# Conditioned adapter kernel: two stores move from ACT's queue into SP's, behind the twelfth and fourteenth load of Wdu

## The chip, the cores and the metric

The kernel runs on one core of one Trainium2 chip. The metric is the device time of one execution in microseconds, median of the runs. All arithmetic is float32. One core has TensorE (PE), VectorE (DVE), ScalarE (ACT), GpSimd (POOL) and SyncE (SP); transfers between HBM and SBUF are carried by 16 DMA engines. Here SP and ACT issue all transfers, each into a hardware queue of its own: q1 in the profile is SP's, q10 is ACT's. Each of the 16 DMA engines serves both queues.

## What is computed

An adapter layer whose two weight matrices differ for each of 16 batches. Small corrections are generated from a condition vector, added to base weights, and used as a down projection with relu and an up projection around a residual:

```python
B, L, DIM, BN, H = 16, 512, 512, 128, 128
dWd = ((h_lang @ Wdd.T + bdd) * 0.1).reshape(B, BN, D)
dWu = ((h_lang @ Wdu.T + bdu) * 0.1).reshape(B, D, BN)
down = relu(einsum('bld,bnd->bln', x, Wd + dWd) + bd)
up   = einsum('bln,bdn->bld', down, Wu + dWu) + bu
return x + up
```

Wdd and Wdu are 65536 x 128 each, 33.5 MB each in float32. x and the result are 16 x 512 x 512, 16.8 MB each.

## The kernel before

Everything of x stays in SBUF, transposed (features on the partitions), in four chunks of 128 features; the result is written over it in place. The 16 batches are cut in three groups of 6, 6 and 4. SBUF tile `x_sb` also lends its space to the tiles of Wdd before x arrives.

1. Wdd phase: 16 products `gen_wdd(p)` (L198), each followed on DVE by a transpose (L291) and a scaled add into `neck` (L298).
2. Down phase: `down` (L219) makes 128 matmuls, interleaved with the last Wdd products and with the first five products of Wdu, and ACT applies relu (L358).
3. Up phase: for each of four chunks c of the output, 16 outputs (one per batch) in four pieces of four (`ups`, L231, 8 matmul instructions a piece); each piece is followed by one more product of Wdu (`gen_wdu(m)`, L209, 16 matmul instructions) as long as there is one. The matmuls of L231 are 128 in all.

Wdu comes in 16 loads of 2048 KB, numbered m = 0 to 15, into a ring of three buffers (`RING = 3`). Load m is issued by SP (L133) as soon as product m - 3 is done (semaphore `generated`), because it overwrites that buffer; product m waits for load m. So from a load's issue to the product that needs it there are three pieces of the up phase less one product.

A store (L118) waits for `out_ready` to reach the number of outputs it covers. There are 14: `store(eng, c, g, b, n)` writes n batches of chunk c, group g. Before the change ACT issues nine of them after its 16 relus, among them (0, 0) and (0, 1), the groups of six batches of chunk 0, 1536 KB each. SP issues five after its last load. Nothing overwrites `x_sb` after that, so nothing but the last line of ACT (L372, which waits for all 14) waits for a store.

```python
def load_wdu(m):
    if m >= RING:
        sp.wait_ge(generated, PAIRS + m - RING + 1)
    sp.dma_start(ring[:, m % RING, :], wdu[m]).then_inc(wdu_loaded[m % RING], 16)
```

Of the kernel before, what the change touches and what calls it, by code (L numbers as in the profile page):

```python
# [23 lines left out]
RING = 3  # L24
# [11 lines left out]
def build(nc, wdd, wdu, bases, small, x, out):  # L36
# [4 lines left out]
    with ExitStack() as ctx:  # L41
# [51 lines left out]
        def x_at(g, c, b, n):  # L93

            at = ((FIRST[g] * DCH) + c * GROUP[g] + b) * SEQ
            return x_sb[:, at:at + n * SEQ]
# [6 lines left out]
        def wdd_slot(k):  # L103
            at = SLOT_OF[k] * 4 * TILE
            return x_sb[:, at:at + 4 * TILE]
# [8 lines left out]
        def store(eng, c, g, b, n):  # L114
            eng.wait_ge(out_ready, c * BATCH + FIRST[g] + b + n)
            at = (c * BATCH + FIRST[g]) * P * SEQ
            here = out[at:at + GROUP[g] * P * SEQ].rearrange("(p b l) -> p b l", p=P, b=GROUP[g])
            eng.dma_start(here[:, b:b + n, :], x_at(g, c, b, n).rearrange("p (b l) -> p b l", b=n))\  # L118
                .then_inc(out_stored, 16)

        def loads_and_stores(sp):
            def load_x(g, c, n):

                at = (FIRST[g] * DCH + c * GROUP[g]) * SEQ * P
                size = n * GROUP[g] * SEQ
                sp.dma_start(x_sb[:, at // P:at // P + size],
                             x[at:at + P * size].rearrange("(p n) -> p n", p=P)).then_inc(x_loaded[g][c], 16)
# [7 lines that stand above are left out]
            def load_wdd(k):  # L135

                at = k * 4 * TILE * P
                sp.dma_start(wdd_slot(k), wdd[at:at + 4 * TILE * P].rearrange("(p n) -> p n", p=P))\  # L138
                    .then_inc(wdd_loaded[SLOT_OF[k]], 16)

            def load_wdd_end(e):

                at = (PAIRS - 2 + e) * 2 * TILE * P
                sp.dma_start(ring[:, e, :], wdd[at:at + 2 * TILE * P].rearrange("(p n) -> p n", p=P))\
                    .then_inc(wdd_end_loaded[e], 16)

            sp.dma_start(raw[:, 0:2, :], bases[0]).then_inc(bases_loaded, 16)  # L147
            for k in range(SLOTS):
                load_wdd(k)
            for k in range(SLOTS, 6):  # L150

                sp.wait_ge(generated, 2 * (k - 3) + 2)
                load_wdd(k)
            load_x(0, 0, 2)
            sp.wait_ge(generated, 8)
            load_wdd(6)

            sp.wait_ge(generated, 10)
            load_x(0, 2, 1)
            load_wdd_end(0)  # L160
            load_wdd_end(1)
            load_x(0, 3, 1)
            sp.wait_ge(generated, 12)
            load_x(1, 0, 1)
            load_x(1, 1, 1)

            sp.wait_ge(generated, PAIRS - 1)
            load_wdu(0)
            load_x(1, 2, 2)
            sp.wait_ge(generated, PAIRS)  # L170
            load_wdu(1)
            load_x(2, 0, 2)
            load_wdu(2)
            load_x(2, 2, 2)
            for m in range(3, PAIRS):
                load_wdu(m)

            store(sp, 0, 2, 0, 4)
            store(sp, 1, 0, 0, 6)
            store(sp, 1, 1, 0, 6)  # L180
            store(sp, 1, 2, 0, 4)
            store(sp, 2, 0, 0, 6)
# [167 lines left out]
        def activations_and_stores(act):  # L350
            act.dma_start(small_sb[:, :], small).then_inc(small_loaded, 16)
            act.wait_ge(small_loaded, 16)

            act.wait_ge(generated, PAIRS - 1)
            act.dma_start(raw[:, 2:4, :], bases[1]).then_inc(up_bases_loaded, 16)
            def relu(b):
                act.wait_ge(down_done, b + 1)
                nc.scalar.activation(neck[:, b, :], main_ps[b % MAIN_BANKS][:, :], ACT.Relu, bias=bd_col)\  # L358
                    .then_inc(relu_done, 1)

            for b in range(BATCH):
                relu(b)
            store(act, 0, 0, 0, 6)
            store(act, 0, 1, 0, 6)
            store(act, 2, 1, 0, 6)
            store(act, 2, 2, 0, 4)
            store(act, 3, 0, 0, 6)
            store(act, 3, 1, 0, 3)
            store(act, 3, 1, 3, 3)
            store(act, 3, 2, 0, 2)  # L370
            store(act, 3, 2, 2, 2)
            act.wait_ge(out_stored, 16 * 14)  # L372

        loads_and_stores(nc.sync)
        products(nc.tensor)
        weights_and_sums(nc.vector)
        activations_and_stores(nc.scalar)


# [47 lines left out]
```

## Time and profile before

| | us |
|---|---|
| time, median of 3 runs | 243.1 (243.03 to 244.51) |
| profiled execution, its own time | 243.72 |
| its span, first to last instruction | 242.3 |
| PE busy | 189.3 (78%) |
| DVE busy | 101.9 (42%) |
| ACT busy | 12.3 (5%) |
| DMA moved | 101.89 MB: 85.00 read, 16.78 written |

The span is what the profile's times count from; the profiled execution's own time is 1.4 us more than it. Busy time of an engine counts its instructions, not the issuing of DMAs. The DMA share of a stretch is the mean busy share of the 16 DMA engines, and GB/s what they moved in it; the share can read a little over 1 since packets are counted by their recorded durations. "us to landing" of a DMA is from its issue to the arrival of its semaphore.

### The profile page before, as it was taken

What the parts mean: (1) busy time and instruction counts of PE and PEld (TensorE: products, weight loads), DVE (VectorE), ACT (ScalarE), POOL (GpSimd) and SP (SyncE); (2) the same over time, 40 slices, a digit from 0 to 9 for tenths busy, and PEclk for the clock granted to TensorE, in tenths of its full rate; (3) what the DMA queues carried; (4) which work ended last, traced back from release to release, by engine and by line L of the source; (5) the groups of instructions that cost most, each with busy time, mean ns of one, the idle gap of its engine ahead of it and who ended that gap; (6) DMA issues with size and microseconds to landing.
All of it is one profiled execution on the core that took longest, in us unless ns stands there. A gap on an engine that the chain in (4) does not pass through costs nothing.

```text
span 242.3 us, 1835 instructions
## 1 busy us (share of the span) xinstructions
PE 189.3 (78%) x768; PEld 72.4 (30%) x768; DVE 101.9 (42%) x130; ACT 12.3 (5%) x17; POOL 0.2 (0%) x4
## 2 busy tenths in 40 slices
PE   0062845829369998799699999999989999997970
PEld 0010211202114332344243433333344543334640
DVE  1005415133250052300200222587777887877880
ACT  0000000000000002230033012100000000000000
POOL 0000000000000000000000000000000000000000
PEclk9999767576977999999979999999999999999997
DMA  7999999999999999999999999999999999999997
GB/s 271 433 433 433 433 433 433 430 433 433 413 453 433 417 425 419 422 431 433 430 430 430 425 427 421 422 422 385 433 429 429 433 430 433 420 423 433 425 423 310
DMA packets 7207, 101.89 MB, mean 421 GB/s; under 512 B 800, under 2 KB 928, under 8 KB 1696
## 3 DMA queue, kind: packets, MB, share of 16 engines
q1 hardware_dynamic: 5616, 91.23, 88.5%
q10 hardware_dynamic: 1584, 10.55, 10.4%
q8 instruction: 6, 0.10, 0.2%
q14 instruction: 1, 0.01, 0.0%
HBM read 85.00 MB, written 16.78 MB: 420 GB/s over the span
## 4 chain that ended last, share of the span: by engine, by line
PE 51%; DMA 44%; SPq 1%; issue 1%; DVE 1%
DMA x_sb<-x 24%; PE main_ps L231 19%; PE main_ps L219 17%; DMA x_sb<-wdd 13%; PE gen_ps L209 10%; DMA ring<-wdu 7%; PE gen_ps L198 5%; SPq L138 0%; DVE x_sb L326 0%; DVE wu L319 0%; SPq L147 0%; SPq L133 0%
## 5 line engine op out<-in xcount | busy, mean ns | idle before, releaser
L291 DVE STREAM_TRANSPOSE turned<-gen_ps 128x512 f32<-128x512 f32 x32 | 22.9, 716 | 114.6 <-PE gen_ps L198 65.3
L198 PE MATMUL gen_ps<-x_sb,small_sb 128*32 128x512 f32 x224 | 37.4, 828 | 36.0 <-DMA x_sb<-wdd 36.0
L219 PE MATMUL main_ps<-x_sb,neck 128*128 128x512 f32 x128 | 60.7, 628 | 5.9 <-DMA x_sb<-x 5.9
L231 PE MATMUL main_ps<-neck,wu 128*128 128x512 f32 x128 | 58.9, 607 | 1.5 <-DVE wu L319 1.4
L326 DVE SCALAR_TENSOR_TENSOR x_sb<-main_ps,small_sb,x_sb 128x512 f32<-128x512 f32 x64 | 48.1, 751 | 11.1 <-PE main_ps L231 5.6
L231 PEld LDWEIGHTS main_ps<-neck,wu 128*128 128x128 f32 x128 | 30.1, 243 | 31.0 <-issue 19.9
L219 PEld LDWEIGHTS main_ps<-x_sb,neck 128*128 128x128 f32 x128 | 24.8, 199 | 42.4 <-issue 33.6
L209 PE MATMUL gen_ps<-ring,small_sb 128*32 128x512 f32 x256 | 30.8, 598 | 1.2 <-DMA ring<-wdu 1.2
L198 PEld LDWEIGHTS gen_ps<-x_sb,small_sb 128*32 128x32 f32 x224 | 9.8, 144 | 62.1 <-issue 62.1
L298 DVE SCALAR_TENSOR_TENSOR neck<-turned,base 128x512 f32<-128x512 f32 x16 | 16.4, 1023 | 0.5
L319 DVE SCALAR_TENSOR_TENSOR wu<-turned,base 128x512 f32<-128x512 f32 x16 | 14.3, 895 | 0.1
L209 PEld LDWEIGHTS gen_ps<-ring,small_sb 128*32 128x32 f32 x256 | 6.8, 109 | 22.5 <-issue 22.5
L358 ACT ACTIVATE neck<-main_ps,small_sb 128x512 f32<-128x512 f32 x16 | 11.0, 687 | 47.5 <-PE main_ps L219 47.5
L358 ACT ACT_TABLE_LOAD x1 | 1.3, 1283 | 92.6 <-PE gen_ps L198 92.6
L198 PE MATMUL gen_ps<-ring,small_sb 128*32 128x512 f32 x32 | 3.9, 597 | 1.0 <-DMA ring<-wdd 1.0
L281 DVE SCALAR_TENSOR_TENSOR base<-wu 128x512 f32<-128x512 f32 x2 | 1.4, 692 | 7.4 <-DMA wu<-bases 7.4
L198 PEld LDWEIGHTS gen_ps<-ring,small_sb 128*32 128x32 f32 x32 | 0.9, 109 | 3.7 <-issue 3.7
L416 POOL MEMSET const-bfloat16-1.0<- 128x1 bf16 x1 | 0.1, 101 | 0.0
L416 POOL MEMSET const-uint8-127<- 128x1 uint8 x1 | 0.1, 101 | 0.0
L416 POOL MEMSET const-float32-0.0<- 128x1 f32 x1 | 0.1, 98 | 0.2 <-issue 0.2
L416 POOL MEMSET const-float32-1.0<- 128x1 f32 x1 | 0.1, 98 | 0.0
## 6 DMA issues: line engine op xcount, KB each, us to landing
ring<-wdu SPq DMA_DIRECT2D x16, 2048.0 KB, 14.5
x_sb<-wdd SPq DMA_DIRECT2D x7, 4096.0 KB, 25.0
x_sb<-x SPq DMA_DIRECT2D x2, 3072.0 KB, 29.1
x_sb<-x SPq DMA_DIRECT2D x4, 1536.0 KB, 35.4
out<-x_sb ACTq DMA_DIRECT2D x4, 1536.0 KB, 14.0
out<-x_sb SPq DMA_DIRECT2D x3, 1536.0 KB, 20.1
ring<-wdd SPq DMA_DIRECT2D x2, 2048.0 KB, 31.4
x_sb<-x SPq DMA_DIRECT2D x2, 2048.0 KB, 36.3
```

The lines of the kernel that those rows point to most:

```text
L198: last = nc.tensor.matmul(gen_ps[p % 2][QUAD * j:QUAD * j + QUAD, :], cond_t[h], wdd_cols(p, h, j), start=(h == 0), stop=(h == 1))
L209: last = nc.tensor.matmul(gen_ps[m % 2][QUAD * j:QUAD * j + QUAD, :], cond[h], ring[:, m % RING, at:at + BANK], start=(h == 0), stop=(h == 1))
L219: last = nc.tensor.matmul(main_ps[b % MAIN_BANKS][:, :], neck[:, b, k * NECK:(k + 1) * NECK], x_col(k, b), start=(k == 0), stop=(k == DCH ...
L231: nc.tensor.matmul(main_ps[(BATCH + u) % MAIN_BANKS][:, :], wu_of(c, b), neck[:, b, :], start=True, stop=True).then_inc(up_done, 1)
L281: nc.vector.scalar_tensor_tensor(out=base[:, :], in0=raw[:, 2 * which + 1, :], scalar=DELTA_SCALE, in1=raw[:, 2 * which, :], op0=ALU.mult, ...
L291: nc.vector.transpose(turned[p % 2][:, :], gen_ps[p % 2][:, :]).then_inc(gen_turned, 1)
L298: nc.vector.scalar_tensor_tensor(out=neck[:, :, col:col + 2 * PER], in0=delta, scalar=DELTA_SCALE, in1=base[:, col:col + 2 * PER].unsqueeze(1)
L319: nc.vector.scalar_tensor_tensor(out=dst, in0=delta, scalar=DELTA_SCALE, in1=mine, op0=ALU.mult, op1=ALU.add).then_inc(weights_ready, 1)
L326: nc.vector.scalar_tensor_tensor(out=x_col(c, b), in0=main_ps[(BATCH + u) % MAIN_BANKS][:, :], scalar=small_sb[:, BU + c:BU + c + 1], in1= ...
L358: nc.scalar.activation(neck[:, b, :], main_ps[b % MAIN_BANKS][:, :], ACT.Relu, bias=bd_col)\
L416: nc = bacc.Bacc("TRN2", target_bir_lowering=False, num_devices=1, dynamic_dma_scratch_size=1024)
```

## The change

The two stores of chunk 0 that cover groups 0 and 1 leave ACT's program and are issued by SP inside the loop over the loads of Wdu: the first right after load m = 11 (the twelfth), the second right after load m = 13 (the fourteenth). Their sizes, source, target, and the counts they wait for (`out_ready` of 6 and 12) stay.

```diff
             for m in range(3, PAIRS):
                 load_wdu(m)
+
+                if m == 8 + RING:
+                    store(sp, 0, 0, 0, 6)
+                if m == 10 + RING:
+                    store(sp, 0, 1, 0, 6)
 
             store(sp, 0, 2, 0, 4)
...
             for b in range(BATCH):
                 relu(b)
-            store(act, 0, 0, 0, 6)
-            store(act, 0, 1, 0, 6)
             store(act, 2, 1, 0, 6)
```

On SP, in the later half of its program, the order is as follows, first before the change (`ring<-wdu` is a load of Wdu, `out<-x_sb` a store; 3072 elements per partition are six batches, 2048 are four):

```order
13 L133 DMA ring<-wdu 128x4096 x13
14 L118 DMA out<-x_sb 128x2048
15 L118 DMA out<-x_sb 128x3072 x2
16 L118 DMA out<-x_sb 128x2048
17 L118 DMA out<-x_sb 128x3072
```

and with the change:

```order
13 L133 DMA ring<-wdu 128x4096 x9
14 L118 DMA out<-x_sb 128x3072
15 L133 DMA ring<-wdu 128x4096 x2
16 L118 DMA out<-x_sb 128x3072
17 L133 DMA ring<-wdu 128x4096 x2
18 L118 DMA out<-x_sb 128x2048
```

Loads 12 and 13 now stand behind one moved store, loads 14 and 15 behind both. The 13 loads of the first row before are m = 3 to 15.

On ACT, the piece of the difference behind the relus (`-` before, `+` with the change):

```order
-L118 DMA out<-x_sb 128x3072 x3
+L118 DMA out<-x_sb 128x3072
```

ACT's first store is now (2, 1); the two in front of it are gone, the rest keeps its order.

## Rows read from the trace of the kernel before

**Rows 1.** The page: DMA by 40 slices of 6.06 us, GB/s, and the total.
```profile
DMA  7999999999999999999999999999999999999997
GB/s 271 433 433 433 433 433 433 430 433 433 413 453 433 417 425 419 422 431 433 430 430 430 425 427 421 422 422 385 433 429 429 433 430 433 420 423 433 425 423 310
DMA packets 7207, 101.89 MB, mean 421 GB/s; under 512 B 800, under 2 KB 928, under 8 KB 1696
```
**Rows 2.** The page: the chain that ended last, shares by engine.
```profile
PE 51%; DMA 44%; SPq 1%; issue 1%; DVE 1%
```
**Rows 3.** PE in order of time: start, us, instructions, idle before and releaser.
```profile
173.51 1.92 PE L209 MATMUL gen_ps<-ring,small_sb 128*32 128x512 f32 x16
175.36 3.81 PE L231 MATMUL main_ps<-neck,wu 128*128 128x512 f32 x8
179.79 1.92 PE L209 MATMUL gen_ps<-ring,small_sb 128*32 128x512 f32 x16 [0.63 <-DMA ring<-wdu]
...
186.03 1.92 PE L209 MATMUL gen_ps<-ring,small_sb 128*32 128x512 f32 x16 [0.57 <-DMA ring<-wdu]
```
**Rows 4.** The last store, ACT's queue: its issue, and its us to landing.
```profile
235.68 0.34 ACTq L118 DMA_DIRECT2D out<-x_sb  x1
...
out<-x_sb ACTq DMA_DIRECT2D x1, 512.0 KB, 6.6
```
**Rows 5.** The first transfer of SP's queue, issued at 0.73: us to landing.
```profile
wu<-bases SPq DMA_DIRECT2D x1, 512.0 KB, 3.8
```
**Rows 6.** ACT's queue: issue of the two stores that move (161.71 and 168.91).
```profile
161.71 7.55 ACTq L118 DMA_DIRECT2D out<-x_sb  x2
```
**Rows 7.** SP's queue: issues of loads 7 and 8, then 10, 11, 12.
```profile
153.55 5.81 SPq L133 DMA_DIRECT2D ring<-wdu  x2
...
170.00 0.33 SPq L133 DMA_DIRECT2D ring<-wdu  x1
...
175.49 0.33 SPq L133 DMA_DIRECT2D ring<-wdu  x1
...
181.77 0.33 SPq L133 DMA_DIRECT2D ring<-wdu  x1
```
**Rows 8.** Loads 7, 8, 10 and 11, each asked alone: us to landing.
```profile
ring<-wdu SPq DMA_DIRECT2D x1, 2048.0 KB, 9.9
...
ring<-wdu SPq DMA_DIRECT2D x1, 2048.0 KB, 12.1
...
ring<-wdu SPq DMA_DIRECT2D x1, 2048.0 KB, 15.9
...
ring<-wdu SPq DMA_DIRECT2D x1, 2048.0 KB, 15.3
```
**Rows 9.** Stretches: columns are us, busy of PE, PEld, DVE, ACT, POOL, PEclk, DMA share, GB/s.
```profile
120.00:160.00 40.00, 40.00 (x147) 14.75 (x146) 10.46 (x13) 6.87 (x10) 0.00 (x0) 0.96 1.01 427
...
160.00:164.00 4.00, 4.00 (x23) 1.24 (x21) 3.60 (x5) 0.00 (x0) 0.00 (x0) 1.00 0.99 418
164.00:168.00 4.00, 4.00 (x16) 1.44 (x8) 2.94 (x4) 0.00 (x0) 0.00 (x0) 1.00 0.97 347
168.00:174.00 6.00, 6.00 (x33) 2.05 (x36) 4.73 (x8) 0.00 (x0) 0.00 (x0) 1.00 1.02 436
174.00:182.00 8.00, 7.37 (x41) 3.37 (x34) 5.96 (x9) 0.00 (x0) 0.00 (x0) 1.00 1.02 434
182.00:200.00 18.00, 17.40 (x74) 8.33 (x74) 14.77 (x19) 0.00 (x0) 0.00 (x0) 1.00 1.01 429
```
**Rows 10.** SP's queue from load 15 on: issues of it and of the five stores.
```profile
199.19 0.33 SPq L133 DMA_DIRECT2D ring<-wdu  x1
199.56 8.21 SPq L118 DMA_DIRECT2D out<-x_sb  x5
```
**Rows 11.** Load 15 and the store behind it: us to landing.
```profile
ring<-wdu SPq DMA_DIRECT2D x1, 2048.0 KB, 11.3
out<-x_sb SPq DMA_DIRECT2D x1, 1024.0 KB, 13.4
```

## The prediction, made before the changed kernel was run

> **What bounds the kernel now.** I read the page's slices first. The DMA line is 9 tenths in every slice but the first and the last, and the GB/s line stays between 413 and 453 with one exception, 385 in the slice from 163.5 [rows 1]. The whole is 101.89 MB; at 429 GB/s that is 237.5 us of the span of 242.3, and the rest is the start (first slice 271 GB/s), the end (310) and small losses. So the transfers fill the span. The chain that ended last gives PE 51% and DMA 44% [rows 2]. That looks like a kernel half bound by PE, so the second view must decide whether PE's part of the chain counts: the end of the program.
>
> The last store is issued at 235.68 and lands 6.6 us later [rows 4]. The same 512 KB, as the program's first transfer with nothing ahead of it, took 3.8 us [rows 5]. So about 2.8 us of the last store's 6.6 are time behind other bytes. PE and DVE could deliver the last output 2.8 us later than now and only then begin to set the end, and delivering it earlier brings nothing as long as the DMA engines have work all the time. The bound is bytes over rate. The time can change by three things only: the bytes (they don't change: the same 14 stores and 16 loads), the rate, and time in which the DMA engines have nothing to do.
>
> PE's order of time shows what the two early stores do now. PE waits twice for a load of Wdu, 0.63 us ahead of product 9 and 0.57 ahead of product 10 [rows 3]. Around that the loads are late: load 7, issued at 153.55, lands in 9.9 us; load 8, issued at 159.0, in 12.1; load 10 in 15.9 and load 11 in 15.3 [rows 7, 8]. From issue to use there are three pieces of the up phase less one product: a piece and product start 5.5 us apart (159.0 less 153.55 in the loads' issues), so 3 x 5.5 - 1.9 = 14.6 us. A load that takes longer makes PE wait; loads 9 and 10 do. What sits between them is the two stores of ACT's queue, issued at 161.71 and 168.91 [rows 6].
>
> **The change part by part.**
>
> *Taken from ACT.* Two issues of about 0.34 us on an engine with nothing to do until its next store, which waits for 44 of the 64 outputs. Price 0.
>
> *The loads 8 to 11 without stores beside them.* One load is 2.097 MB, at 427 to 429 GB/s [rows 9] 4.9 us. Load 7 lands at 153.55 + 9.9 = 163.45. Alone in the queue, load 8 follows at 168.4, 9 at 173.2, 10 at 178.1, 11 at 183.0. PE starts product 8 at 173.5 as now, product 9 at 179.8 - 0.63 = 179.2, product 10 at 186.0 - 0.63 - 0.57 = 184.8, product 11 at about 190.4. Each load is there 5 to 7.4 us ahead. The two waits vanish, and PE, DVE and the later issues move forward by 1.2 us.
>
> *Do the DMA engines run dry there?* This is the step that could cost. PE asks for a load every 5.5 us and the engines need 4.9, so the work ahead of them shrinks by 0.6 us per load. Load 11 is issued at 175.49 and would land at 183.0: 7.5 us. What would a load take with nothing ahead? The first transfer took 3.8 us for 0.524 MB, of which 1.2 are bytes at 429 GB/s and 2.6 are not [rows 5]; a load of 2.097 MB would take 2.6 + 4.9 = 7.5. So the queue is just about empty when load 11 arrives, and it is then filled: store (0, 0) follows load 11 within 0.4 us, 1.57 MB or 3.7 us of work, and load 12 is issued at 181.1 while that store still runs to 186.7. The cost is the gap at load 11 alone. Below, it is 0 (the 2.6 us may lie behind the bytes, at the landing, and then there is spare work). Above, were the 16 engines not all at the same point, and the whole 2.6 us ahead of the bytes, some would stand idle 1 us. I take 0, since the row puts the load right at the border.
>
> The Trainium skill bears on this gap (DMA: Bandwidth & Descriptors, section Anatomy of one DMA): it fits a transfer by a fixed 2.0 us plus bytes at 436 GB/s, with most of the fixed part at the completion. That fit is made for another issuing path, and by it an empty queue would deliver a load in an estimated 6.8 us, so the engines would still hold 0.7 us of work and the gap would be 0. No run here shows where the fixed part lies; the sum goes by the row.
>
> *The stores' new place on SP.* Store (0, 0) is issued at about 175.9, store (0, 1) at about 187.1; SP waits for PE in both places, so the issues of 0.33 to 0.43 us cost nothing, and their counts (6 and 12 outputs) have long been reached, since ACT could issue them at 161.71 and 168.91 [rows 6]. Queued behind them in the same queue are loads 12 to 15. Load 12 is issued at 181.1 and lands at 183.0 + 3.7 + 4.9 = 191.6; product 12 wants it at 197.2 - 1.2 = 196.0. Load 13 lands at 196.5, wanted at 201.6. Store (0, 1) ends at 200.2, load 14 lands at 205.1, wanted at 207.1. Load 15 lands at 210.0, wanted at 212.6. The least margin is 2.0 us, at load 14. No wait comes back.
>
> *What a store and a load in one queue cost each other.* The trace has load, then store in SP's queue: load 15 lands at 199.19 + 11.3 = 210.5, the 1024 KB store behind it at 199.56 + 13.4 = 213.0 [rows 10, 11], 2.5 us for 1.05 MB, the full rate. Store, then load isn't in it. From below 0; from above the 2.6 us that a transfer takes beyond its bytes [rows 5], twice, since there are two such places. I take 0: where both queues were served side by side the engines went between reads and writes at 434 to 436 GB/s [rows 9].
>
> *The rate.* From 160 to 182 the engines moved 4 x 418 + 4 x 347 + 6 x 436 + 8 x 434 = 9148, over 22 us 416 GB/s [rows 9]. Against 429 that is 13 x 22 / 429 = 0.7 us lost, all of it where the first store begins (347 GB/s from 164 to 168). It may belong to the second queue's start or to the first writes to the output. Where it belongs to the writes, it comes again at 183. From one side it is 0, from the other -0.7. I take 0.
>
> *The end.* Every byte is issued by the time it was, or 1.2 us sooner, from 188 on. The DMA engines stay full to the end; the last store is issued at 234.5 and lands at the same 242.3. Its wait behind other bytes grows from 2.8 to 4.0 us.
>
> **Sum.** 243.7 (the profiled execution) + 0 (issues) + 0 (gap) + 0 (order in the queue) + 0 (rate) = 243.7. The median of the runs before is 0.6 below that execution, so on the median the forecast is 243.1.
>
> **The rivals.** About 1% (2.4 us) is what a measurement of this kernel can tell from no change.
>
> *A: faster, since the lost 0.7 us is the second queue's.* Then 243.1 - 0.7 = 242.4. For it: the dip stands exactly where ACT's queue begins. Against it: the slice from 218.2, where ACT's queue begins again beside SP's, reads 425 and 423 [rows 1], no dip. The Trainium skill (same page, section Issuing engines are not separate DMA queues) has it that transfers of all issuing engines run on the same 16 DMA engines and interleave, so that the choice of queue gives no bandwidth; by that, rival A brings 0. The rows at 434 to 436 GB/s with both queues active agree with it, the 347 does not.
>
> *B: faster, since PE sets the end after all.* The chain names PE for half of the span. If the last store's 6.6 us were its own, the end would move by the 1.2 us that PE no longer waits: 241.9; with A as well 241.2. Against it stand 3.8 us for the same size and the DMA share of 9 tenths to the end.
>
> *C: slower, since a load behind a store in the same queue begins only when the store's writes are confirmed.* At two places up to 2.6 us, with the DMA engines idle: 243.1 + 5.2 = 248.3. It decides from 1.2 us a place on, where it passes 1%. Below 2.0 us a place PE doesn't wait for it, but the idle DMA time comes out at the end just the same. Against it: packets of both kinds interleave at full rate.
>
> *D: slower, since the engines run dry from load 9 or 10 on.* If a load needed 8.7 us with an empty queue instead of 7.5, the gaps at loads 10 and 11 would add up to about 1.2 us: 244.3. Within 1% too.
>
> **How the numbers follow.** No change in what bounds (within 0.3 us of 243.1) 62%; A 18%; B, with or without A, 5%; C 5%, two thirds of it past 1%; D 10%. All but C's upper part lie between 241.2 and 244.4, so within 1% holds 0.95, slower 0.03, faster 0.02. The runs before reach to 244.5 by themselves. The range is 242.0 to 244.5: it takes in A and D and leaves out B and C.
>
> **What would show it.** PE's two waits ahead of products 9 and 10 gone and no other in their place; load 11 landing in about 7.5 us; loads 12 and 14 in 10.5 and 12.7; the DMA share at 1 with at most a small dip near 177; the last store issued near 234.5 and landing in about 7.8 us; the span at 242.3. The low rate of 347 should be seen again near 183 to 187 if it belongs to the writes, and be gone if A holds. The forecast is wrong if the DMA share falls below 0.95 between 175 and 205, or if the last store lands in the same 6.6 us as before from an earlier issue.

## The result: a little slower, 0.6 to 0.8%

| | us |
|---|---|
| before, median of 22 runs | 242.96 (242.84 to 244.51) |
| changed, median of 22 runs | 244.69 (243.56 to 248.0) |
| ratio, with 95% interval | 1.0061 (1.0039 to 1.0083) |
| changed again, 12 runs, beside 29 of before | 245.91 (243.68 to 246.81), ratio 1.0075 (1.0044 to 1.0106) |

The forecast was 243.1 in a range of 242.0 to 244.5. The ratios compare the runs that lie within 1.5% of the fastest of their kernel, so that the three longest of the changed kernel (247.31 to 248.0, the profiled one among them) are left out of 1.0061, while the medians and ranges of this table take in all. No single run of the changed kernel came down to the level of most runs of before, and its runs are spread over 4 us where those of before are spread over 2. The profiled execution is one of the long ones (247.89 us, span 246.4); a second profile of the same kernel, near the lower end (244.49, span 243.0), stands beside it below.

The page of the changed kernel, DMA by slices of 6.16 us, GB/s, and the chain that ended last:

```profile
DMA  7999999999999999999999999999999999999994
GB/s 266 425 431 457 468 431 425 423 425 425 424 427 410 436 425 413 433 447 408 428 428 428 431 435 426 425 418 367 407 310 429 427 436 432 419 428 425 436 413 188
...
PE 52%; DMA 41%; DVE 1%; issue 1%; SPq 1%
```

Against [rows 1]: the share still reads 9 tenths everywhere, but GB/s drops to 367, 407 and 310 from 166 to 185 where there had been one slice of 385. The same stretches as in [rows 9], columns as there:

```profile
120.00:160.00 40.00, 40.00 (x147) 14.66 (x146) 10.48 (x13) 6.87 (x10) 0.00 (x0) 0.96 1.01 427
...
160.00:164.00 4.00, 4.00 (x23) 1.22 (x21) 3.60 (x5) 0.00 (x0) 0.00 (x0) 1.00 1.02 430
164.00:168.00 4.00, 4.00 (x15) 1.44 (x8) 2.96 (x4) 0.00 (x0) 0.00 (x0) 1.00 0.98 381
168.00:174.00 6.00, 6.00 (x33) 2.06 (x36) 4.73 (x8) 0.00 (x0) 0.00 (x0) 1.00 0.99 390
174.00:182.00 8.00, 8.00 (x42) 3.71 (x35) 6.42 (x9) 0.00 (x0) 0.00 (x0) 1.00 1.03 360
182.00:200.00 18.00, 17.37 (x75) 8.22 (x74) 14.72 (x19) 0.00 (x0) 0.00 (x0) 1.00 0.99 412
...
235.00:246.40 11.40, 1.52 (x4) 0.58 (x2) 2.10 (x3) 0.00 (x0) 0.00 (x0) 0.68 0.70 291
```

From 164 to 174 only loads are under way (the first store is issued at 175.85), and they move 381 to 390 GB/s. That is the rate at which PE asks for them: 2.097 MB every 5.48 us is 383, and PE is busy in the whole stretch. The DMA engines have next to nothing ahead of them; their share reads 0.98 and 0.99 all the same, so **the busy share hardly shows this shortage, GB/s does**. From 174 to 182 it is 360, below even that rate. In steps of 2 us the lowest point is clear:

```profile
180.00:182.00 2.00, 2.00 (x14) 0.90 (x7) 1.70 (x2) 0.00 (x0) 0.00 (x0) 1.00 1.06 246
182.00:184.00 2.00, 2.00 (x6) 1.46 (x5) 1.58 (x3) 0.00 (x0) 0.00 (x0) 1.00 0.84 295
```

By 180 load 11 (issued at 175.5) and the first store were in SP's queue, 3.67 MB, so PE's demand doesn't explain these 4 us; they alone cost 1.5 us. The profile of the change with 5 extra matmuls (below), where PE is as late as here, has the same: 254 GB/s from 180 to 182. From 160 to 182 the changed kernel's mean is 385, against 416 before: 44 x 22 / 429 = 2.3 us of DMA time lost instead of 0.7. From 182 to 218 it is 421, 0.6 us more. The last 2 us of the 4.1 in span are the end: in the last 11.4 us 3.32 MB are moved, 7.7 us of work at 429, so 3.7 us of that stretch are idle; in the last 7.3 us before it was 1.7. The last transfers run out more slowly than before (rows of before, then of the change; the share of the 16 engines is the last column but one):

```profile
240.00:241.00 1.00, 0.00 (x0) 0.00 (x0) 0.00 (x0) 0.00 (x0) 0.00 (x0) 0.50 0.62 254
241.00:242.30 1.30, 0.00 (x0) 0.00 (x0) 0.00 (x0) 0.00 (x0) 0.00 (x0) 0.50 0.13 50
...
242.00:243.00 1.00, 0.00 (x0) 0.00 (x0) 0.00 (x0) 0.00 (x0) 0.00 (x0) 0.50 0.61 250
243.00:244.00 1.00, 0.00 (x0) 0.00 (x0) 0.00 (x0) 0.00 (x0) 0.00 (x0) 0.50 0.25 102
244.00:246.40 2.40, 0.00 (x0) 0.00 (x0) 0.00 (x0) 0.00 (x0) 0.00 (x0) 0.50 0.08 31
```

PE, with the waits that remain (answering to [rows 3]):

```profile
179.08 1.93 PE L214 MATMUL gen_ps<-ring,small_sb 128*32 128x512 f32 x16
...
184.67 1.92 PE L214 MATMUL gen_ps<-ring,small_sb 128*32 128x512 f32 x16
...
196.55 1.92 PE L214 MATMUL gen_ps<-ring,small_sb 128*32 128x512 f32 x16 [0.63 <-DMA ring<-wdu]
...
209.94 1.92 PE L214 MATMUL gen_ps<-ring,small_sb 128*32 128x512 f32 x16 [2.35 <-DMA ring<-wdu]
```

The waits ahead of products 9 and 10 are gone, as forecast, and others stand ahead of products 12 and 14. SP's queue, issues from load 9 on (7 loads and 7 stores), then us to landing of loads 8, 9, 10, 11 and 12 in this order:

```profile
164.51 11.30 SPq L133 DMA_DIRECT2D ring<-wdu  x3
175.85 0.43 SPq L118 DMA_DIRECT2D out<-x_sb  x1
181.07 5.92 SPq L133 DMA_DIRECT2D ring<-wdu  x2
187.03 0.44 SPq L118 DMA_DIRECT2D out<-x_sb  x1
192.25 6.61 SPq L133 DMA_DIRECT2D ring<-wdu  x2
198.90 8.12 SPq L118 DMA_DIRECT2D out<-x_sb  x5
```
```profile
ring<-wdu SPq DMA_DIRECT2D x1, 2048.0 KB, 9.3
...
ring<-wdu SPq DMA_DIRECT2D x1, 2048.0 KB, 9.8
...
ring<-wdu SPq DMA_DIRECT2D x1, 2048.0 KB, 9.5
...
ring<-wdu SPq DMA_DIRECT2D x1, 2048.0 KB, 12.4
...
ring<-wdu SPq DMA_DIRECT2D x1, 2048.0 KB, 15.3
```

The time to landing was to fall by 0.6 us with each load, to 7.5 at load 11. It stops falling at 9.3 to 9.8: in a stream of loads 5.5 us apart, one load takes 4.4 to 4.9 us beyond its bytes with next to nothing ahead of it. Load 11 takes 12.4, with the store issued 0.4 us behind it in the same queue; the forecast had the store's bytes wait until load 11's were done.

### The profile page after: what moved, and what is told of

Same layout as the page of the kernel before. It is cut to its first block, busy times and chain, and to the rows that moved or that the text cites. A ratio compares the mean times of both kernels' runs of the same rounds, so it can differ in the third digit from the quotient of the medians.

```text
span 246.4 us, 1835 instructions
## 1 busy us (share of the span) xinstructions
PE 187.1 (76%) x768; PEld 72.1 (29%) x768; DVE 101.8 (41%) x130; ACT 12.3 (5%) x17; POOL 0.2 (0%) x4
## 4 chain that ended last, share of the span: by engine, by line
PE 52%; DMA 41%; DVE 1%; issue 1%; SPq 1%
DMA x_sb<-wdd 23%; PE main_ps L236 19%; PE main_ps L224 17%; DMA x_sb<-x 11%; PE gen_ps L214 10%; DMA ring<-wdu 7%; PE gen_ps L203 7%; DVE neck L303 0%; SPq L138 0%; DVE x_sb L331 0%; DVE turned L296 0%; DVE wu L324 0%; SPq L147 0%; SPq L133 0%
## 5 line engine op out<-in xcount | busy, mean ns | idle before, releaser
L203 PE MATMUL gen_ps<-x_sb,small_sb 128*32 128x512 f32 x224 | 35.3, 787 | 38.1 <-DMA x_sb<-wdd 38.1
```

The source lines that it names most:

```text
L203: last = nc.tensor.matmul(gen_ps[p % 2][QUAD * j:QUAD * j + QUAD, :], cond_t[h], wdd_cols(p, h, j), start=(h == 0), stop=(h == 1))
```

## The experiments

Three theories went in. **Dry**: without a store among them the DMA engines catch up with the loads and lack work. **Order**: a load behind a store in one queue begins late. **First write**: the loss is tied to the first store's writes.

**Where the stores stand.** Stores on SP behind other loads, and stores left with ACT but held back by a wait.

```diff
 # e2: behind loads 8 and 10; e8: 10 and 12; e4: 13 and 15
-                if m == 8 + RING:
+                if m == 8:
-                if m == 10 + RING:
+                if m == 10:
 # e3, on the kernel before; e7: PAIRS + 11 and PAIRS + 13
+            act.wait_ge(generated, PAIRS + 9)
             store(act, 0, 0, 0, 6)
+            act.wait_ge(generated, PAIRS + 11)
             store(act, 0, 1, 0, 6)
```

> The changed kernel unaltered, for a second profiled execution. Theory 'dry' (with no store among them the DMA engines catch up with loads 9 to 11, and idle while PE has not yet released the next buffer): GB/s between 164 and 182 about 382 to 410, since a load of 2.097 MB every 5.5 us is 382 GB/s; median 244.3. Theory 'order' (a load behind a store in one queue begins late): the rate is full from 164 to 182, and the gaps are at load 12 and load 14, near 187 and 200; same median. Theory 'first write' (the first store's writes slow the reads beside them, as 347 GB/s from 164 to 168 before): one dip 4 us behind the issue of the first store, near 180; median 244.3 with the dip twice as deep as before.

> The two stores on SP as in the change, but behind loads 8 and 10 instead of 11 and 13, so that they are issued near 161.7 and 170.4, as ACT issued them before. Dry: the DMA engines have work throughout, median back at 243.0. Order: nothing changes but the place, loads 9 and 11 now begin late behind a store, median 244.5. First write: the dip comes at 165 as before, 0.7 us deep, median 243.0.

> The two stores on SP behind loads 10 and 12, one load sooner than the change, issued near 170.4 and 181.5. Dry: at load 10 the engines still hold 0.7 us more than at load 11, so most of the loss is gone, median 243.5. Order: unchanged against the change, 244.5 to 245.9. First write: unchanged too.

> The two stores on SP, later still: behind loads 13 and 15, issued near 187 and 198. Dry: two more loads at 382 GB/s instead of 429, 0.6 us of DMA time lost for each, median 244.5 + 1.2 = 245.7. Order: only loads 14 and 15 stand behind a store, one place instead of two, median 243.8. First write: the same dip, only later, median 244.5.

> The two stores stay in ACT's queue, but ACT waits for the products that release loads 12 less one and 14 less one, so they are issued near 175.6 and 186.8, at the same moments as in the change. Dry: the time of the change, 244.5, since the gap lies ahead of the stores. Order: no load stands behind a store in its queue, median 243.0. First write: a dip near 179, about 244.5.

> The two stores stay in ACT's queue, issued at the moments at which the kernel with stores behind loads 13 and 15 issues them (near 186.8 and 198.0). Dry: the same time as that kernel, 246.05 at its median, since the DMA engines lack work from load 11 to 13 in both; GB/s between 180 and 190 about 385. Order: no load stands behind a store, so 243.1 to 243.5. Both together: about 245.

The rows of this table come from two sets of runs (8 and 10, 11 and 13, 13 and 15 and the first of ACT in one, the others in the other), each with its own runs of the kernel before.

| stores behind loads | queue | median (range), us | ratio (95%) |
|---|---|---|---|
| 8 and 10 | SP | 243.48 (242.9 to 244.8) | 1.0008 (0.9985 to 1.0032) |
| 10 and 12 | SP | 244.06 (242.9 to 246.1) | 1.0021 (0.9987 to 1.0055) |
| 11 and 13, the change | SP | 245.91 (243.7 to 246.8) | 1.0075 (1.0044 to 1.0106) |
| 13 and 15 | SP | 246.05 (245.2 to 248.5) | 1.0134 (1.0084 to 1.0183) |
| issued as in the change | ACT | 243.52 (242.9 to 246.6) | 1.0016 (0.9985 to 1.0048) |
| issued as behind 13 and 15 | ACT | 244.75 (244.1 to 246.7) | 1.0065 (1.0034 to 1.0096) |

The later the stores, the longer the time, in either queue, at the median and, but for 0.03 us, at the fastest run too (242.90, 242.87, 243.68 and 245.22 in SP's queue): that is the theory dry, and SP's queue in itself costs nothing measurable when the stores go in early. Some of these medians lie between two groups of runs: of the change 5 of 12 run in 243.7 to 244.5 and 7 in 245.9 to 246.8, of ACT's first row 7 in 242.9 to 243.7 and 5 in 245.0 to 246.6; what parts the groups comes below. But at the same moment of issue ACT's queue does better by 1.3 us (246.05 against 244.75), so dry alone doesn't do. The kernel with the stores behind loads 13 and 15 shows the shortage most plainly, in loads 10 to 13 (issued at 168.2, 173.7, 179.2 and 184.8), us to landing in this order:

```profile
ring<-wdu SPq DMA_DIRECT2D x1, 2048.0 KB, 9.9
...
ring<-wdu SPq DMA_DIRECT2D x1, 2048.0 KB, 9.3
...
ring<-wdu SPq DMA_DIRECT2D x1, 2048.0 KB, 8.6
...
ring<-wdu SPq DMA_DIRECT2D x1, 2048.0 KB, 8.8
```

With next to nothing ahead a load takes 8.6 to 8.8 us here. First write fails as a theory of its own: the stores of all these kernels have a first write, and the time depends on when. Where the engines have work ahead there is no dip at all: the kernel before with 2 extra matmuls (below) has its first store issued at 159.9 and reads

```profile
164.00:168.00 4.00, 4.00 (x22) 1.15 (x20) 3.35 (x5) 0.00 (x0) 0.00 (x0) 1.00 1.01 431
```

But with a short queue the deepest 2 us stand near a late store's entry, not anywhere among the loads: 246 at 180 in the change (store issued at 175.85), 262 at 190 with the stores behind 13 and 15 (185.22), 313 at 177 with ACT's first row (175.34). Dry says why the rate is 383 there, not why it falls below. That part of the loss stays open.

**One store at a time.** e5 moves the first store only, e6 the second only; the other stays with ACT.

```diff
 # e6
-                if m == 8 + RING:
-                    store(sp, 0, 0, 0, 6)
...
+            store(act, 0, 0, 0, 6)
             store(act, 2, 1, 0, 6)
```

> Only the first store moves, to SP behind load 11; (0, 1) stays in ACT's queue and is issued near 168.9. Dry: 3.7 us of store work comes at 168.9, just as the queue gets short, so nothing is lost, median 243.2. Order: load 12 stands behind one store, half the loss of the change, median 243.9. First write: one dip, now at 172, median 243.1 to 243.5.

> Only the second store moves, to SP behind load 13; (0, 0) stays in ACT's queue and is issued near 161.7. Dry: 3.7 us of store work at 161.7 and no more until 187, the queue shrinks by 0.6 us a load and holds over 2 us up to load 12, median 243.2. Order: load 14 stands behind a store, half the loss, median 243.9. First write: the dip at 165 as before, 243.1.

e5: 243.14 (242.81 to 245.6), ratio 1.0016 (0.9983 to 1.0049). e6: 243.0 (242.85 to 243.25), ratio 0.9979 (0.9959 to 0.9999). At the median neither half costs anything that can be measured, both together 0.7%. A cost per store moved would have shown half of it each time. A cover that is gone only when both stores are late fits: one store of 3.7 us among loads 8 to 11 is enough at the median. It isn't always for e5: five of its twelve runs lie at 244.8 to 245.6, where one of 35 of the kernel before does, and its profile, of such a run, has 381 GB/s from 182 to 190. The store at 168.9 seems to cover less than the one at 161.7. In e6's profile the stretch has its full rate:

```profile
160.00:182.00 22.00, 22.00 (x97) 8.51 (x96) 17.66 (x24) 0.00 (x0) 0.00 (x0) 1.00 1.01 428
```

**Why the same kernel spreads.** The profiles differ at 119, long before any store. Stretch 119 to 122 and the 24 matmuls there, first of before, then of the second profile of the changed kernel (fences in this order; the granted clock is the third column from the end: 1.00 is the level of 2.4 GHz, 0.50 that of 1.2 GHz, and a figure between them a mix of both):

```profile
119.00:122.00 3.00, 2.52 (x4) 1.15 (x5) 0.18 (x1) 0.00 (x0) 0.00 (x0) 0.72 1.01 431
...
119.48 12.26 PE L219 MATMUL main_ps<-x_sb,neck 128*128 128x512 f32 x24 [2.26 <-DMA x_sb<-x]
```
```profile
119.00:122.00 3.00, 2.72 (x7) 1.28 (x8) 0.00 (x0) 0.69 (x1) 0.00 (x0) 1.00 1.00 426
...
119.28 10.57 PE L224 MATMUL main_ps<-x_sb,neck 128*128 128x512 f32 x24 [2.27 <-DMA x_sb<-x]
...
160.00:182.00 22.00, 22.00 (x97) 8.96 (x96) 17.60 (x24) 0.00 (x0) 0.00 (x0) 1.00 1.01 423
```

After a wait of 2.3 us PE's clock is granted at 0.72 in one execution and at 1.00 in the other. At 0.72 the 24 matmuls take 1.7 us longer, and all later products and releases of Wdu buffers come 1.9 us later (the first moved store is issued at 175.85 against 173.97): that much less work ahead of the DMA engines. Where the clock held, the changed kernel keeps 423 GB/s from 160 to 182 instead of 385. To test this, matmuls with an unused result were put into that wait. Each is two instructions of 0.456 us.

```diff
             gen_wdu(0)
+            gen_free(PAIRS + 1)
+            for _ in range(5):
+                nc.tensor.matmul(gen_ps[1][:, :], neck[:, 6, 0:NECK], x_col(0, 6), start=True, stop=True)
             pe.wait_ge(x_loaded[1][2], 16)
```

> The kernel before, with 5 more matmuls (128x512, result unused) behind the first product of Wdu, in the 2.3 us in which PE waits there for x. Theory 'phase': in the profiled executions of before, of the change and of the stores behind loads 10 and 12 the granted clock is 0.61 to 0.87 from 119 to 126 and the 24 matmuls there take 12.26 us, in the second profile of the change it is 1.00 and they take 10.57; all of PE's later work, and with it each release of a Wdu buffer, is then 1.7 us sooner and the transfers have 1.7 us more work ahead. The extra matmuls keep PE busy over the wait: clock 1.00, 24 matmuls in 10.6 us, every time near the lower edge of before, 242.9 to 243.2, median 242.95. Rival 'noise' (the runs above 243.5 come from the memory): still 3 in 10 above 243.5, median 243.05.

> The change with the same 5 matmuls. Phase: PE's later work is always the sooner one, every run in the lower part of the change's runs, 243.6 to 244.6, median 244.0. Noise: as spread as the change, 243.6 to 248, median 245.0.

> The kernel before with 9 such matmuls, 4.1 us in a wait of 2.3: PE's later work is 1.8 us later than with 5 of them, with no clock to lose. Phase: the transfers have 1.8 us less ahead, every time as in the upper part of before, 243.5 to 244.5, median 244.1. If the last outputs set the end instead, 1.8 us later than with 5 matmuls, 244.8. Noise: the distribution of before, median 243.05, since PE has 2.8 us to spare at the end.

> The change with 9 such matmuls. Phase: every time as in the upper part of the change, 246 to 248, median 246.7; against w3, 2.6 us more. GB/s between 164 and 182 near 385, a load per 5.5 us. Noise: as the change, median 245.0.

> The kernel before with 2 of the extra matmuls (each is two instructions of 0.456 us, so 1.8 us) in PE's wait of 2.3 us: the clock should hold and nothing is delayed. 5 of them took 4.56 us, held the clock and delayed PE to just where the lower clock had put it (24 matmuls done at 131.7), and the median was 243.73. Phase: PE's later work 1.7 us sooner than there, median 242.95, nothing above 243.4. Noise: about 3 in 10 above 243.5.

> The change with 2 of the extra matmuls. Phase: 243.6 to 244.6, median 243.9, against 246.06 with 5 of them. Noise: 243.6 to 248.

> Both stores in ACT's queue at the moments of the change, with 2 of the extra matmuls. If only the moment counts: as the change with the same 2, 243.9. If a load behind a store in its own queue costs something besides: 0.7 us less than it, 242.95 to 243.2, as the lower runs of the same kernel without extra matmuls (242.89 to 243.69).

> Both stores in ACT's queue at the moments of the change, with 5 of the extra matmuls, PE 1.7 us later. If only the moment counts: as the change with the same 5, 246.06. If the queue counts too: about 245.3, the level of its own upper runs without extra matmuls (245.0 to 246.6).

> Only the second store moves (SP, behind load 13), (0, 0) stays with ACT near 160, with 2 of the extra matmuls (PE early, clock held). The kernel before with the same 2 missed its 242.95 (median 244.24): in its profile the two stores 7 us apart held up a load until PE waited 2.86 us and lost its clock from 182 to 190. One store there instead of two: PE waits under 1 us, median 242.95, nothing above 243.4. Rival: one store is enough for that wait, part of the runs near 244.3.

> The same with 5 of the extra matmuls, PE 1.7 us later. Dry: the store at 161.7 puts 3.7 us of work ahead of loads 9 to 12, so the loss of the change at this point of PE (246.06) and of both stores late with ACT (245.34) is gone: median 243.2, at most 243.7 as the kernel before with 5 of them. Rival (the loss belongs to the second store behind load 13): 244.5.

I had counted a matmul as one instruction, so five took 4.56 us, not 2.3, and nine took 8 us. The first four expectations are therefore off in place: five held the clock but delayed PE to where the lower clock puts it (24 matmuls done at 131.7), nine to 3.5 us later. Two (1.8 us) held the clock and delayed nothing (done at 129.9). In the order of PE's delay, medians (ranges):

| kernel | 2 extra: PE soon | 5 extra: PE 1.7 us later | 9 extra: 5.2 us later |
|---|---|---|---|
| before | 244.24 (242.9 to 244.5) | 243.73 (243.0 to 245.0) | 247.07 (246.6 to 248.8) |
| the change | 244.06 (243.6 to 244.4) | 246.06 (245.5 to 247.1) | 249.66 (248.9 to 251.2) |
| both late, ACT's queue | 242.87 (242.8 to 243.1) | 245.34 (245.0 to 247.0) | |
| second store only | 242.94 (242.8 to 243.5) | 243.83 (243.2 to 244.7) | |

(One of the 12 executions of the last kernel with 5 extra took 405 us and is left out of its range; the median is the same with it. It was the profiled one, so no trace shows this cell at its usual time.)

Read across a row: the change goes from 244.06 to 246.06 when PE is 1.7 us later, and its twelve runs with the clock held lie within 0.8 us where 34 runs without had lain between 243.56 and 248. So most of the spread of the changed kernel is the point in time of PE's work, and "noise of the memory" alone falls. Read down the middle column: with a store at 161.7 (before, second only) 243.7 to 243.8; without one (the change, ACT late) 245.3 to 246.1. That is the early store's cover, 1.6 to 2.3 us. From 160 to 182, of the change with 5 extra and then of before with 5 extra:

```profile
160.00:182.00 22.00, 22.00 (x97) 8.53 (x96) 17.62 (x24) 0.00 (x0) 0.00 (x0) 1.00 1.00 388
```
```profile
160.00:182.00 22.00, 21.97 (x97) 8.51 (x96) 17.72 (x24) 0.00 (x0) 0.00 (x0) 1.00 1.00 420
```

With 9 extra the kernel before is 3.3 us slower than with 5, though its last output had room by the forecast's reckoning: its last store is issued at 238.99, 3.3 us later than in the kernel before without extras, and takes 6.4 us against 6.6. So that far PE's delay does reach the end. The change stays 2.6 us behind it.

**A miss that says something.** The kernel before with 2 extra was expected at 242.95 and eight of its twelve runs lie at 244.05 to 244.47. Its profile, PE in order of time and the stretches:

```profile
172.03 1.92 PE L209 MATMUL gen_ps<-ring,small_sb 128*32 128x512 f32 x16 [0.27 <-DMA ring<-wdu]
...
180.55 2.75 PE L209 MATMUL gen_ps<-ring,small_sb 128*32 128x512 f32 x16 [2.86 <-DMA ring<-wdu]
...
182.00:190.00 8.00, 8.00 (x33) 3.20 (x26) 5.08 (x7) 0.00 (x0) 0.00 (x0) 0.82 1.00 426
200.00:208.00 8.00, 7.96 (x36) 2.72 (x29) 6.33 (x9) 0.00 (x0) 0.00 (x0) 1.00 1.03 381
```

Here the two early stores hold up a load until PE waits 2.86 us, the clock is granted at 0.82 afterwards, and PE comes so late that the DMA engines lack work from 200 to 208 (381 GB/s). With one early store (second only, 2 extra) PE waited 0.18 us in all and no run passed 243.51. So too much cover costs as well, by way of PE's waits, and these waits do reach the end. The kernel before without extras has a group of such runs too, 38 of the 133 run beside the experiments at 244 and above; their mean granted clock over the whole span is 0.941, that of the others 0.933. That they are the executions with PE early fits this, but none of them was profiled.

**The queue.** Both stores late, at the same moments, clock held: SP 244.06, ACT 242.87, 1.2 us apart and with ranges that don't meet. With 5 extra 246.06 against 245.34, and without extra matmuls, behind loads 13 and 15, 1.3 us. GB/s from 160 to 182 with 2 extra, of the change and of ACT late:

```profile
160.00:182.00 22.00, 22.00 (x97) 8.90 (x96) 17.67 (x24) 0.00 (x0) 0.00 (x0) 1.00 1.00 414
```
```profile
160.00:182.00 22.00, 22.00 (x97) 8.99 (x96) 17.59 (x24) 0.00 (x0) 0.00 (x0) 1.00 1.01 427
```

13 x 22 / 429 = 0.7 of the 1.2 us are lost there; in the second profile of the change, without extras and with the clock held, it was 423, 0.2 us. What the engines do differently in that stretch, with the same bytes issued within 0.5 us of each other, was not tested and stays open.

## Why the prediction was wrong, point by point

- **"The bound is bytes over rate."** Right as an account of where the time goes: what was lost shows as GB/s below 429 or as idle DMA engines at the end. But from 160 to 182 it was PE, busy throughout, that set how fast loads were asked for, and PE's time moves the end, as 2 and 9 extra matmuls in the kernel before showed.
- **"The two waits vanish", PE and later issues 1.2 us sooner.** Right up to product 11 (product 10 at 184.67, forecast 184.8). Then the loads came late and waits of 0.63 and 2.35 us stood ahead of products 12 and 14, in the profiled execution; 0.44 and 0.18 in the second profile.
- **"Do the DMA engines run dry there? I take 0."** This step failed. Its term was the time of a load with nothing ahead, 7.5 us, made from the program's first transfer [rows 5], when all queues and engines were idle, and the gap was put at 0 because load 11 just reached it. For idle engines 7.5 is about right. In the execution of 405 us each matmul instruction took 1.15 us instead of 0.46, and PE asked for loads so seldom that the engines were often idle; the 16 loads took, at the median,

```profile
ring<-wdu SPq DMA_DIRECT2D x16, 2048.0 KB, 7.7
```

But it isn't where a stream of loads 5.5 us apart runs short: there the time stops falling at 8.6 to 9.8 us, so that in the profiled execution the engines are short from load 8 or 9 on and not at load 11. In place of 0, 2.3 us were lost from 160 to 182, against 0.7 before. The Trainium skill (DMA: Bandwidth & Descriptors, section Anatomy of one DMA), by which an estimated 6.8 us would have been enough, is further off; the trace doesn't agree. The rows of before held a hint: the latency of load 7 had come down to 9.9 [rows 8], and 347 GB/s from 164 to 168 [rows 9] is a rate below what the engines can do, with a share of 0.97.

- **"The rate": 0.7 us lost by the second queue's start or by the first writes.** Neither reading is enough. With only loads under way the changed kernel also falls short (381 from 164 to 168, 390 to 174), so a good part of the old dip was a short queue, which the early store then filled. The forecast said that the low rate would be seen again near 183 to 187 if it belonged to the writes: 246 and 295 from 180 to 184 are near that, but with work ahead the first write costs nothing (431). The two seem to be needed together, and that isn't shown.
- **Rival D** (dry from load 9 or 10 on, 8.7 us for a load) was the mechanism in the main, at 10%, and was priced at 1.2 us. The change costs 1.7 us at the median and up to 5, since the shortage depends on PE's clock 45 us earlier, which was nowhere in the forecast, and since the last transfers then run out more slowly; why they do wasn't tested.
- **The order in one queue, taken at 0, and rival C.** Early it is 0 (stores behind loads 8 and 10). Late it is 0.7 to 1.3 us against ACT's queue; C's mechanism, idle engines at a load behind a store, is not shown by any run.
- **The end.** The last store was to be issued at 234.5 and to land 7.8 us later. In the profiled execution it is issued at 237.35 and takes 9.1, in the second profile at 233.2 and takes 9.8.
- **The sign.** A DMA share below 0.95 between 175 and 205 was to show the forecast wrong. The stretches of [rows 9] in that time stay at 0.99 and above; only the 2 us from 182 to 184 show it, at 0.84.

## What to carry to other kernels

A DMA share of 1.00 doesn't say that the DMA engines have enough to do; compare GB/s with the best stretch, and compare the time to landing from one load to the next: where it stops falling, as here at 8.6 to 9.8 us, there is next to nothing ahead. Where transfers bound a kernel and the loads wait for buffers to be released, a store is also the work that fills the gap between two releases, so it is to be spread among the loads: here one early store and one late did at least as well as any other order. Take the latency of a load from a load in the same stretch, not from the program's start.

Three versions beat both kernels by a hair: the second store only, as it is (0.9979, 0.9959 to 0.9999) and with two extra matmuls (0.9977, 0.9955 to 0.9998), and both stores late in ACT's queue with two extra matmuls (0.9978, 0.9960 to 0.9997). Their medians, 242.87 to 243.0, are those of the kernel before in its better executions; what they do away with is the rest. With 17 versions tried and intervals that end just under 1, this is no proven gain.

## What the runs showed of the hardware

The first store in ACT's queue behind the relus starts late beside a busy SP queue. In the kernel before it is issued at 161.71; the DMA queues from 161.7 to 165.2, and then from 165.2 to 166:

```profile
q1 hardware_dynamic: 92, 1.43, 106.7%
```
```profile
q1 hardware_dynamic: 9, 0.15, 64.0%
q10 hardware_dynamic: 4, 0.05, 14.4%
```

No packet of q10 for 3.5 us. Whether that is due to the queue having been unused isn't shown; a load in SP's queue needs 4.4 to 4.9 us beyond its bytes here, where the first transfer of the program needed 2.6.

While the queue is short the packets of the loads are recorded longer, which is why the share stays near 1. In the change, of SP's queue, from 170 to 171 and from 181 to 182:

```profile
q1 hardware_dynamic: 26, 0.43, 101.2%
```
```profile
q1 hardware_dynamic: 13, 0.21, 99.4%
```

That is 0.62 us of an engine for a packet of 16 KB in the first and 1.22 in the second.

And behind a wait of 2.3 us PE's clock is granted at 0.55 to 0.72 from 119 to 122 in seven of the ten profiles without extra matmuls, and at 1.00 in the other three. With 1.8 us of matmuls inside the wait it was 1.00 in all four profiles taken.
